# Convolution of an SSM block by ScalarE and VectorE in float32, and the state update on the freed PSUM bank

### What is the reference?

```python
zxbcdt = einsum('bld,df->blf', x, in_proj_w)
z, xBC, dt = split(zxbcdt, [2048, 2048 + 2304], axis=-1)
xp = pad(xBC, ((0, 0), (3, 0), (0, 0)))
y_conv = conv_b
for k in range(4):                                  # causal convolution, 4 taps per channel
    y_conv = y_conv + xp[:, k:k + L, :] * conv_w[3 - k]
x_part, B, C = split(silu(y_conv), [2048, 2048 + 128], axis=-1)
# per token: state = state * exp(A * dt) + (x * dt) B ;  y = state . C      (32 heads of 64, state 128)
g = (y + x_part * D) * silu(z)
out = (g * rsqrt(mean(g ** 2) + eps) * norm_w) @ out_proj_w
```

### Which lines change?

TensorE's diagonal products go, and with them the diagonal matrices that VectorE built ahead of the stage. ScalarE now evicts the projection twice, as raw bfloat16 and as the first tap with the bias in a float32 tile `acc`; VectorE adds the other three taps, each waiting for the one before, and copies the last three columns to the next group's tile; ScalarE applies SiLU to `acc`. The new-state product goes to bank K, one part earlier in the body; VectorE's sum of it comes right behind the gate, and the order of the other parts changes on all three engines. The core of the diff:

```diff
...
     c.a.ip.up(ins)
 
 
-def pe_a_conv(c, e, kind, n):
-    raw, cc = raw_tile(c, kind, n)
-    k = CV[kind, n]
-    if k >= 2:
-        e.wait_ge(c.a.conv.sem, k - 1)
-    e.wait_ge(c.a.xev.sem, XEV[kind, n])
-    for k in range(4):
-        ins = e.matmul(c.pb["K"][:, 0:512], c.dw[:, cc * 512 + k * 128:cc * 512 + (k + 1) * 128],
-                       raw[:, k:k + 512], start=(k == 0), stop=(k == 3))
-    c.a.cvm.up(ins)
-
-
 def pe_a_xT(c, e, n):
 
-    e.wait_ge(c.a.conv.sem, CV["x", n])
+    e.wait_ge(c.a.conv.sem, XEV["x", n])
     if n >= 1:
         e.wait_ge(c.a.U.sem, n)
     if n % 16 == 3:
...
 
 
 def pe_a_G(c, e, m):
-    i = 16 * m - 7
-    if i > 0:
-        e.wait_ge(c.a.S.sem, i)
+    if m > 0:
+        e.wait_ge(c.a.tY.sem, 16 * m - 7)
     for q in range(4):
         ins = e.matmul(c.pb["F"][:, q * 128:(q + 1) * 128], bc_chunk(c, "B", m, q),
                        bc_chunk(c, "C", m, q), start=True, stop=True)
...
 
     m, hg, q = i // 16, i // 4 % 4, i % 4
     if i >= 1:
-        e.wait_ge(c.a.S.sem, i)
+        e.wait_ge(c.a.tY.sem, i)
     if i == 0:
         e.wait_ge(c.a.Gm.sem, 1)
     if i % 16 == 9 and m + 1 < NMEGA:
...
 
 def pe_a_state(c, e, i):
     m, hg, q = i // 16, i // 4 % 4, i % 4
-    e.wait_ge(c.a.tY.sem, i + 1)
+    if i >= 1:
+        e.wait_ge(c.a.S.sem, i)
     e.wait_ge(c.a.BT.sem, m + 1)
     e.wait_ge(c.a.Xt.sem, 16 * m + 4 * hg + 4)
-    c.a.st.up(e.matmul(c.pb["F"][:, 0:512], c.BT[:, (m % 2) * 512 + q * 128:(m % 2) * 512 + (q + 1) * 128],
+    c.a.st.up(e.matmul(c.pb["K"][:, 0:512], c.BT[:, (m % 2) * 512 + q * 128:(m % 2) * 512 + (q + 1) * 128],
                        c.Xt[:, q * 2048 + hg * 512:q * 2048 + (hg + 1) * 512],
                        start=True, stop=True))
 
...
             e.wait_ge(c.a.res.sem, 8 * m)
         if b >= 0:
             pe_a_Y(c, e, b)
+        if even and 0 <= b + 2 < NB:
+            pe_a_D(c, e, b + 2)
         if n < NB:
             if c2 == 0:
                 pe_a_ip(c, e, "B", n // 16)
...
                 pe_a_ip(c, e, "C", n // 16)
             pe_a_ip(c, e, "x", n)
         if 0 <= i < NB:
+            pe_a_state(c, e, i)
+        if n < NB:
+            pe_a_ip(c, e, "z", n)
+        if 0 <= i < NB:
             pe_a_inter(c, e, i)
-        if even and 0 <= b + 2 < NB:
-            pe_a_D(c, e, b + 2)
-        if n < NB:
-            if c2 == 1:
-                pe_a_conv(c, e, "B", n // 16)
-            if c2 == 2:
-                pe_a_conv(c, e, "C", n // 16)
-            pe_a_ip(c, e, "z", n)
-        if even and 0 <= b + 3 < NB:
-            pe_a_D(c, e, b + 3)
-        if n < NB:
-            pe_a_conv(c, e, "x", n)
         if 0 <= n - 1 < NB:
             pe_a_xT(c, e, n - 1)
         if c2 == 3 and n < NB:
             pe_a_BT(c, e, n // 16)
-        if 0 <= i < NB:
-            pe_a_state(c, e, i)
+        if even and 0 <= b + 3 < NB:
+            pe_a_D(c, e, b + 3)
         if c2 == 4 and n < NB:
             pe_a_G(c, e, n // 16)
         if c2 == 15 and m >= 0:
             pe_a_out(c, e, m)
 
 
+def act_a_xev(c, e, kind, n):
+
+    raw, cc = raw_tile(c, kind, n)
+    k = XEV[kind, n]
+    e.wait_ge(c.a.ip.sem, IP_TURN[kind, n] + 1)
+    if kind == "x" and n >= 16:
+        e.wait_ge(c.a.Y.sem, n - 15)
+        e.wait_ge(c.a.xT.sem, n - 15)
+    if kind != "x" and n >= 2:
+        e.wait_ge(c.a.int.sem, 16 * (n - 1))
+        e.wait_ge(c.a.Gmm.sem, n - 1)
+        e.wait_ge(c.a.BTm.sem, n - 1)
+    c.a.xev.up(e.copy(raw[:, 3:515], c.pb["A"][:, 0:512]))
+    if k >= 3:
+        e.wait_ge(c.a.conv.sem, k - 2)
+    c.a.acc.up(e.activation(c.acc[:, (k % 2) * 512:(k % 2 + 1) * 512], c.pb["A"][:, 0:512],
+                            AF.Identity, bias=c.convb_sb[:, cc:cc + 1],
+                            scale=c.convw_sb[:, cc * 4:cc * 4 + 1]))
+
+
 def act_a_conv(c, e, kind, n):
     raw, cc = raw_tile(c, kind, n)
-    e.wait_ge(c.a.cvm.sem, CV[kind, n])
-    c.a.conv.up(e.activation(raw[:, 3:515], c.pb["K"][:, 0:512], AF.Silu,
-                             bias=c.convb_sb[:, cc:cc + 1]))
+    k = XEV[kind, n]
+    e.wait_ge(c.a.cv.sem, k)
+    c.a.conv.up(e.activation(raw[:, 3:515], c.acc[:, (k % 2) * 512:(k % 2 + 1) * 512], AF.Silu))
 
 
 def act_a_exp(c, e, n):
...
         n, i = b + 16, b + 4
         if 0 <= i - 1 < NB:
             act_a_sb(c, e, i - 1)
-        if b % 2 == 0:
-            if 0 <= b + 2 < NB:
-                act_a_exp(c, e, b + 2)
-            if 0 <= b + 3 < NB:
-                act_a_exp(c, e, b + 3)
-        if n < NB and c2 == 1:
-            act_a_conv(c, e, "B", n // 16)
-        if n < NB and c2 == 2:
-            act_a_conv(c, e, "C", n // 16)
+        if b % 2 == 0 and 0 <= b + 2 < NB:
+            act_a_exp(c, e, b + 2)
+        if n < NB:
+            if c2 == 0:
+                act_a_xev(c, e, "B", n // 16)
+            if c2 == 1:
+                act_a_xev(c, e, "C", n // 16)
+            act_a_xev(c, e, "x", n)
+        if b % 2 == 0 and 0 <= b + 3 < NB:
+            act_a_exp(c, e, b + 3)
+        if n < NB:
+            e.wait_ge(c.a.ip.sem, IP_TURN["z", n] + 1)
+            if n >= 16:
+                e.wait_ge(c.a.gate.sem, n - 15)
+            c.a.z.up(e.activation(c.sz[:, c2 * 512:(c2 + 1) * 512], pb["B"][:, 0:512], AF.Silu))
         if 0 <= n - 1 < NB:
             k = n - 1
             e.wait_ge(c.a.xT.sem, k + 1)
...
                         [list(c.U.ap[0]), [2048, 4], [1, 128]]),
                 v3(pb["T1"], 4)))
         if n < NB:
-            e.wait_ge(c.a.ip.sem, IP_TURN["z", n] + 1)
-            if n >= 16:
-                e.wait_ge(c.a.gate.sem, n - 15)
-            c.a.z.up(e.activation(c.sz[:, c2 * 512:(c2 + 1) * 512], pb["B"][:, 0:512], AF.Silu))
+            if c2 == 0:
+                act_a_conv(c, e, "B", n // 16)
+            if c2 == 1:
+                act_a_conv(c, e, "C", n // 16)
             act_a_conv(c, e, "x", n)
             if c2 == 3:
                 k = n // 16
...
             c.a.rs.up(e.activation(c.rs4, c.rs4, AF.Exp, bias=0.0, scale=-0.5))
 
 
-def dve_a_xev(c, e, kind, n):
+def dve_a_cv(c, e, kind, n):
 
     raw, cc = raw_tile(c, kind, n)
-    m = n if kind in "BC" else n // 16
-    h0 = (m % 2) * NXBC * 3 + cc * 3
-    h1 = ((m + 1) % 2) * NXBC * 3 + cc * 3
-    e.wait_ge(c.a.ip.sem, IP_TURN[kind, n] + 1)
-    if kind == "x" and n >= 16:
-        e.wait_ge(c.a.Y.sem, n - 15)
-        e.wait_ge(c.a.xT.sem, n - 15)
-    if kind != "x" and n >= 2:
-        e.wait_ge(c.a.int.sem, 16 * (n - 1))
-        e.wait_ge(c.a.Gmm.sem, n - 1)
-        e.wait_ge(c.a.BTm.sem, n - 1)
-    if m >= 1:
-        e.wait_ge(c.a.xev.sem, XEV[kind, n - (1 if kind in "BC" else 16)])
-    e.tensor_copy(raw[:, 0:3], c.halo[:, h0:h0 + 3])
-    e.tensor_copy(c.halo[:, h1:h1 + 3], c.pb["A"][:, 509:512])
-    c.a.xev.up(e.tensor_copy(raw[:, 3:515], c.pb["A"][:, 0:512]))
+    nxt, _ = raw_tile(c, kind, n + (16 if kind == "x" else 1))
+    k = XEV[kind, n]
+    acc = c.acc[:, (k % 2) * 512:(k % 2 + 1) * 512]
+    e.wait_ge(c.a.xev.sem, k)
+    e.wait_ge(c.a.acc.sem, k)
+    for tap in range(3):
+        c.dve_own.up(e.scalar_tensor_tensor(acc, raw[:, tap:tap + 512],
+                                            c.convw_sb[:, cc * 4 + 3 - tap:cc * 4 + 4 - tap], acc,
+                                            ALU.mult, ALU.add))
+        e.wait_ge(c.dve_own.sem, c.dve_own.n)
+    c.a.cv.up(e.tensor_copy(nxt[:, 0:3], raw[:, 512:515]))
 
 
 def dve_a_M(c, e, n):
...
 
 def dve_a(c, e):
     s, pb, own = c.s, c.pb, c.dve_own
-    e.memset(c.halo[:, 0:NXBC * 3], 0.0)
-    for cc in range(NXBC):
-        for k in range(4):
-            e.tensor_scalar(c.dw[:, cc * 512 + k * 128:cc * 512 + (k + 1) * 128], c.idb,
-                            c.convw_sb[:, cc * 4 + 3 - k:cc * 4 + 4 - k], None, ALU.mult)
+    e.memset(bass.AP(c.xs.tensor, c.xs.offset, [list(c.xs.ap[0]), [515, 16], [1, 3]]), 0.0)
+    e.memset(bass.AP(c.bc.tensor, c.bc.offset, [list(c.bc.ap[0]), [515, 4], [1, 3]]), 0.0)
     for c2 in range(16):
         ins = e.tensor_scalar(c.dskip[:, c2 * 128:(c2 + 1) * 128], c.idb,
                               c.drep_sb[:, c2:c2 + 1], None, ALU.mult)
...
             if c2 == 0:
                 e.wait_ge(s["wout"], 16)
             wsl = c.woutb[:, c2 * 1024:(c2 + 1) * 1024]
-            own.up(e.tensor_scalar(wsl, wsl, c.normw_sb[:, c2:c2 + 1], None, ALU.mult))
+            c.a.wo.up(e.tensor_scalar(wsl, wsl, c.normw_sb[:, c2:c2 + 1], None, ALU.mult))
+        if 0 <= i < NB:
+            mi, hg, q = i // 16, i // 4 % 4, i % 4
+            e.wait_ge(c.a.st.sem, i + 1)
+            e.wait_ge(c.a.tmp.sem, i + 1)
+            if i % 4 == 0 and i >= 16:
+                e.wait_ge(c.a.sb.sem, i - 12)
+            elif i % 4 > 0:
+                e.wait_ge(c.a.sb.sem, i)
+            c.a.S.up(e.tensor_add(c.Sst[:, hg * 512:(hg + 1) * 512],
+                                  c.tmpS[:, (i % 2) * 512:(i % 2 + 1) * 512], pb["K"][:, 0:512]))
```

(37 more changed lines are left out.)

### What did one profiled run look like?

The page is one execution under the profiler, slowest core; times in us unless marked ns, Lnnn a source line. Parts: engine busy times, 40 slices in busy tenths (PEclk is TensorE's granted clock), DMA queues, the critical chain, the costliest instruction groups (busy, mean ns, idle before and its releaser), DMA issues. The chain is left out here.

```text
span 4758.7 us, 71871 instructions; the slowest of 8 cores (4744.0 to 4758.7 us)
## 1 busy us (share of the span) xinstructions
PE 3784.6 (80%) x22122; PEld 1634.8 (34%) x22122; DVE 2060.9 (43%) x3591; ACT 2132.2 (45%) x2702; POOL 275.2 (6%) x363
## 2 busy tenths in 40 slices
PE   0321898988989889778887778898989899899996
PEld 0210444444444444333333223333333333333332
DVE  0540343333433334346664545656464433533324
ACT  0320342343423434212221234465767687787881
POOL 0000010000100001100000101100000000000000
PEclk9975999999989999879888889999999999999997
DMA  9568312222122221031123334463545434334334
GB/s 123 145 136 108 94 59 81 83 70 79 59 81 87 67 79 59 36 115 74 73 75 123 126 111 149 130 202 119 197 133 184 144 125 160 123 130 153 116 118 151
DMA packets 211623, 532.41 MB, mean 112 GB/s; under 512 B 61920, under 2 KB 77408, under 8 KB 199392
## 3 DMA queue, kind: packets, MB, share of 16 engines
q1 hardware_dynamic: 173072, 371.41, 23.4%
q0 software_dynamic: 19760, 80.90, 8.4%
q10 hardware_dynamic: 18432, 75.51, 5.0%
HBM read 462.86 MB, written 119.28 MB: 122 GB/s over the span
## 5 line engine op out<-in xcount | busy, mean ns | idle before, releaser
L1935 ACT ACTIVATE pt<-pEF,ebias 128x1024 bf16<-128x1024 f32 x576 | 616.5, 1070 | 603.4 <-PE pEF L1811 346.4
L1935 ACT ACTIVATE pt<-pCD,ebias 128x1024 bf16<-128x1024 f32 (+1 forms) x576 | 586.1, 1018 | 0.1
L731 PE MATMUL pA<-xnb,winm 128*128 128x512 bf16 x1152 | 310.3, 418 | 203.8 <-DMA winm<-winb_h 182.4
L1837 PE MATMUL pA<-pt,vb 128*64 128x512 bf16 (+3 forms) x2304 | 440.6, 381 | 5.6 <-DVE yraw L2085 2.3
L1843 PE MATMUL pB<-pt,ones 128*64 128x512 bf16 (+3 forms) x2304 | 423.6, 369 | 0.0
L1749 PE MATMUL pT<-xn,wsm 128*128 128x512 bf16 x1024 | 268.6, 398 | 57.1 <-DVE t L2010 51.6
L938 ACT ACTIVATE M<-pCD 128x1024 bf16<-128x1024 f32 x128 | 131.1, 1024 | 406.3 <-PE pCD L801 405.8
L1811 PE MATMUL pEF<-q,kb 64*128 64x512 bf16 (+1 forms) x1152 | 223.1, 383 | 57.8 <-DMA vb<-vh 45.3
L731 PE MATMUL pB<-xnb,winm 128*128 128x512 bf16 x1024 | 245.9, 383 | 0.2
L1811 PE MATMUL pCD<-q,kb 64*128 64x512 bf16 (+2 forms) x1152 | 213.0, 364 | 29.2 <-ACT pt L1935 25.4
L2091 DVE RECIPROCAL den<-den 128x256 f32<-128x256 f32 x128 | 220.1, 1735 | 30.2 <-ACT den L1922 30.0
(11 more groups left out here) (217 smaller groups left out, 6371.1 us busy)
## 6 DMA issues: line engine op xcount, KB each, us to landing
winm<-winb_h SPq DMA_DIRECT2D x272, 256.0 KB, 2.6
xa<-x SPq DMA_DIRECT2D x64, 512.0 KB, 5.8
wsm<-wqkb_h SPq DMA_DIRECT2D x128, 256.0 KB, 3.2
xb<-x SPq DMA_DIRECT2D x64, 512.0 KB, 7.9
wbg<-wpb_h SPq DMA_DIRECT2D x18, 1024.0 KB, 6.8
xtm<-x SPq DMA_DIRECT2D x32, 512.0 KB, 4.2
xrt<-x SPq DMA_DIRECT2D x32, 512.0 KB, 3.5
x<-xrt SPq DMA_DIRECT2D x32, 512.0 KB, 2.7
```

The costliest lines, as they stand in the source:

```text
L731: ins = e.matmul(bank[:, 0:512], c.winm[:, (i % 4) * DM + kc * 128:(i % 4) * DM + (kc + 1) * 128], c.xnb[:, kc * 512:(kc + 1) * 512], star ...
L1837: e.matmul(c.pb["A"][64 * half:64 * half + 64, off:512], c.vb[:, slot + kt * 128 + 64 * half:slot + kt * 128 + 64 * half + 64], c.pt[:, pt ...
L1935: c.f.exp.up(e.activation(out, banks, AF.Exp, bias=c.ebias[:, 1:2], scale=0.125))
```

### How long did it take before?

| what | value |
|---|---|
| time, median of 3 (lowest to highest) | 4769.33 us (4759.49 to 5001.32) |
| the profiled execution: time, span | 4760.23 us, 4758.7 us |
| busy share of the span: TensorE, VectorE, ScalarE, GpSimd | 80%, 43%, 45%, 6% |
| 1100 to 1400 us (SSM stage), busy in 300 us: TensorE, VectorE, ScalarE | 262.91, 105.83, 104.32 us |
| granted TensorE clock in that stretch | 0.93 |

### Did it help?

Change in run time: -1.2%.

The changed kernel takes 0.9876 of the time of before (95% interval 0.9847 to 0.9905): 4703.96 and 4706.39 us.

A forecast was written before the change was run, and what follows sets the result against it. The prediction took TensorE to bound the SSM stage: four bodies in about 32.5 instead of 34.8 us, 2.3 to 3.5 us saved 28 times, 65 to 100 us in all. It forecast 4680 us, 4595 to 4765 in 8 cases of 10.

The forecast's parts named there:

- the last group left out: Last group of the SSM stage: it has no convolution, so the prediction counted no gain there.
- Where the gain comes from: TensorE, pair of bodies: 1.7 us of diagonal products and 0.9 us of exponential wait go, 17.4 to some 14.5 us.
- priced the order at one wait: VectorE's new order: one wait for tY in four bodies, about 3.5 us, giving back half the gain.
- The wait for tY: Every fourth Y product: about 3.5 us from TensorE's readiness to tY, which stands behind the three taps.
- The steps that go before tY: Two ScalarE evictions of about 0.6 us each, then VectorE's three taps, 2.25 us, some 2.6 with gaps and short copy.
- the terms: Four bodies save 2.3 to 3.5 us, 28 times: 65 to 100 us; nothing counted for first group's weight waits or last group.
- The way to the other side: VectorE and ScalarE, each late for the other, stretch every body 1 us: about 4880 us; slower by over 2%: 0.10.

### Why was the prediction right in its total, with a loss too small and the last group left out?

The measured time, 4704 to 4706 us, lies within the range that was given (4595 to 4765), 25 us above the 4680 that were forecast, and below the time of before. Of the chances, 0.46 lay on a gain of over 2% and 0.44 on one within 2%; the second is what came.

- **The main cause of the outcome.** The change takes the four diagonal products of each tile off TensorE and shortens its bodies, and then gives most of that back, because on VectorE the scaled old-state product (tY) stands behind the three taps: TensorE waits for it 15 times in five groups, 59.6 us in all, and works at a lower clock behind each wait. With nothing but tY moved ahead of the taps the kernel took 4580.09 us, 125 us less than the change and 3.9% less than before (4767.52 us beside it on the same chip). The order is worth more than twice the change's own gain of some 60 us.

- **Where the gain comes from: right.** The prediction took 1.7 us of products and 0.9 us of a wait for the exponential from a pair of bodies of 17.4 us and came to 14.5 us, 2.9 less, 23 us for the eight pairs of a group. A pair without the wait takes 858.30 - 843.77 = 14.5 us, and with tY moved a whole group takes 172.7 us where it took 198.0, 25 less. The parts of the change carry this together. With the products alone taken out of the kernel before it took 4679.8 to 4683.88 us, 86 us less, since the state's chain (new-state product, sum on VectorE, copy on ScalarE, next old-state product) then held an odd body for 1.09 us. With the taps left out of the changed kernel it took 4553.23 to 4558.41 us: all else in the change (the order, the bank of its own for the state update, the evictions on ScalarE) is worth some 126 us more once the products are gone. And with the state update put back on the old bank and near its old place the changed kernel took 5256.19 to 5266.46 us, 10% more than before, each state step waiting for tY. The forecast priced the order at one wait; by these runs it also decides how much of the products' time is gained. What the bank and the place each do by themselves is not shown.

- **The wait for tY: place right, price too small.** The prediction counted 3.5 us once in four bodies, 14 us a group. The wait is 4.0 us in the mean of 15, and it drags a second cost that the sum did not have: behind the wait the granted clock is 0.50, and the same Y, D and x products take 2.6 us longer in the mean. That is 6.6 us instead of 3.5, but three times in a group, not four: the fourth would come in a group's first body, behind the output projection, and no wait for tY stands there. Three times 6.6 is some 20 us; moving tY gave 17.8 us a group back, 10.1 of idle time and 7.7 of busy time, since small waits for tY and the exponential stayed.

- **Why the wait was longer.** The steps that go before tY were sized from other operations. The eviction into float32 takes 0.79 us where 0.6 was taken from a bfloat16 copy, and the taps with their short copy take from 858.65 to 862.12, 3.5 us, where 2.6 was said; one of the three ran beside GpSimd's scaling of the state and took twice its time.

- **What the terms came to.** The prediction expected 65 to 100 us from the 112 bodies that project, 9 to 14 in each of seven groups. From the start of the first of these bodies (its skip product with `dskip`, at 554.0 us before and 544.9 after) to the seventh gram diagonal, the VectorE step that closes a group, it was 47 us in the two profiled cores (1353.0 to 1305.9 us) and 48.7 in the median of the eight: 8.4 in the first of the seven groups, 1.1 in the next and 7.5 in the mean of the other five. Before those bodies, where the first group's projections wait for weights, it counted nothing, and in the median of the eight cores they begin at 542.0 us for 544.1. The last group, which has no convolution, it also put at nothing, and that fell from 134.0 to 124.3 us: there TensorE had waited 11.5 us for the state copy, 9.2 us for the exponential and 7.3 us for tY, and after the change 0.5, 4.6 and 2.9 us. These 9.7 us hid a part of the loss that was mis-sized, so the total came out nearer than its terms, which was luck.

- **The way to the other side** was that VectorE and ScalarE, late for each other, stretch every body by 1 us. That the same work in another order runs at 4580.09 us shows that their load was not the limit.

### What carries over to other kernels?

When work moves from the busiest engine to one that works in a fixed order, look at what stands behind it in that order and who waits for that: a product that is ready and waits behind three unrelated steps can cost more than the steps themselves (here 6.6 us for some 3.5). Price a wait of TensorE by its length and by the slower clock in the trace behind it. Before taking work off an engine, look for the chain that stands just behind it; here that was the state's chain, and the products alone, without the rest of the change, gave 86 us where the rest was worth another 126.

### What did the runs show of the hardware?

A tap beside GpSimd's multiplication takes twice as long. Three taps from 858.6 us, the first begun 0.1 us after GpSimd's, and three from 852.4 us with GpSimd at rest (duration minimum, median, maximum):

```profile
L1000 DVE SCALAR_TENSOR_TENSOR acc<-xs,convw_sb,acc x3: 750/752/1485, 858.7 to 861.1; 128x512 f32<-128x512 bf16 x3
```

```profile
L1000 DVE SCALAR_TENSOR_TENSOR acc<-xs,convw_sb,acc x3: 750/750/752, 852.4 to 854.1; 128x512 f32<-128x512 bf16 x3
```

The first tap took 1485 ns, the others 750. The Trainium skill, "SBUF — State Buffer", section "Who interferes with whom", says that a VectorE instruction with two SBUF inputs contends with a GpSimd instruction that reads SBUF, over a port pair that is an exclusive lock, so that the order of issue decides who waits. The trace agrees in the main: the tap ends after GpSimd's multiplication does, at 860.14 and 859.59. But it ends 0.55 us behind it and not a whole tap of 0.75, so in this trace not all of the tap waits. GpSimd is held in its turn: its multiplication takes 1.04 us here and 1.36 us at 870.95, where VectorE had begun the M product, with both inputs in SBUF, at 870.72. No run took this overlap away by itself.

The eviction with bias and scale, each read per partition, takes 792 ns, the plain copy of the same tile 590 ns. The Trainium skill, "ScalarE: Activation LUTs", section "What ACT_TABLE_LOAD costs", puts about 93 ns on each such operand, so two would be 186 ns by estimate; the 202 ns between the two rows agree with that, though the eviction also writes float32 where the copy writes bfloat16. The kernel before has the cleaner pair: two SiLUs of the same shapes and types take 689 ns with such a bias (L930) and 600 ns without (L979), 89 ns for one operand.
